# Layer 1's first heads and second batch's queries set beside the last down projections, its third batch's projections moved into step 0

## The chip, the cores and the metric

The kernel runs as one program on one NeuronCore of a Trainium2 chip. TensorE (PE in the profile) multiplies matrices into PSUM, VectorE (DVE), ScalarE (ACT) and GpSimd (POOL) work element by element, and SyncE (SP) issues most of the transfers. Each engine takes its own instructions in the order of the program and meets the others at semaphores. The metric is the device time of one execution in microseconds (us), lower is better.

## The reference

`x` is 16 batches of 256 tokens by 256 features. Two layers follow each other, each an attention over a context and a feed-forward part, and each part is added to `x` behind a gate:

```python
x = x + tanh(g_xattn[0]) * L0_xattn(layernorm(x), ctx, ctx, mask, ...)      # 16 heads of 16 features
x = x + tanh(g_ffn[0])   * L0_ffn(layernorm(x), w_gate, w_up, w_down)       # quantized, 768 wide
x = x + tanh(g_xattn[1]) * L1_xattn(layernorm(x), ctx, ctx, ...)            # 16 heads again, no mask
x = x + tanh(g_ffn[1])   * L1_ffn(layernorm(x), w_router, w_gate, w_up, w_down)   # 32 experts, top 1
```

In an attention, q, k and v are projections (256 by 256) of the normed `x` and of the context; a head's probabilities are softmax(q k / 4), its output is their product with v, and a last projection follows. The down projection of layer 0's feed-forward part is `o @ lpbq_dequant(w_down).T` on quantized activations; it needs a maximum over all tokens first, so all of it comes after all of the gate and up products.

## The kernel before

The program has five stretches: attention of layer 0, its gate and up products, its 16 down projections (one for each batch), attention of layer 1, and the experts. The change touches the seam between the downs and the attention of layer 1.

**An attention layer runs in steps and slots.** Step s is divided into 16 slots (s, k), and every engine's program walks the same list of slots and emits its part of each. Slot (s, k) holds, in this order: head k of batch s in its second pass (`pe_scores_t`, line 363: keys by queries; ACT takes the exponential, line 737); head k of batch s + 1 in its first pass (`pe_scores`, line 339: queries by keys, to find each row's maximum; DVE takes it, `dve_max`, line 1001); and pieces of other batches: every four heads the product with the values (`pe_av`, line 380), for batch s − 1 the transposes of its heads (line 421, slots 5 and 6), of its normed output (line 327, slot 8), its output projection (line 438, slot 10), and for batch s − 2 its transposes for the router (slot 4) and the router (line 456, slot 7).

**The projections of a batch start at a slot that `head_start(b)` names.** From there, at offset 0 PE makes the keys (line 320), at 1 it transposes the normed rows (line 327), at 3 it makes the queries (line 320) and at 13 the values (line 412). A query or key tile leaves PSUM as three bf16 parts. ACT writes a copy and the first part (`act_split`, lines 767 and 770), POOL the remainder (`pool_rest`, line 1478), DVE the second part (`dve_mid`, line 1007), POOL the third (`pool_low`, line 1483). SP then writes the parts into the stacks QS and KS, 6 transfers for a batch's keys and 6 for its queries (`sp_stack`, line 1663); a head's matmuls wait for all 6. In layer 1, `head_start` gives batch 0 slot (-2, 0), batch 1 slot (-2, 10), batch 2 slot (-1, 10), and every later batch b slot (b − 2, 0).

**The maxima** are negated, split into three bf16 parts by POOL for eight heads at a time (`pool_maxima`, lines 1524 to 1530), transposed by PE (`pe_maxima`, line 348), copied by ACT (line 753) and sent by ACT's own queue into rows 96 to 99 of QS (line 757), where the second pass reads them.

**The first 20 slots of layer 1 lie beside the downs.** `early_slots` hands them out behind downs 1 to 12; slot (-2, 11) is the last. The others, from (-2, 12) on, come after all the downs. Down b (`pe_down`, line 590) is 36 matmuls into PSUM bank b % 6; it waits until bank b % 6 was read, and until DVE and ACT have made its input (DVE lines 1299 and 1307, ACT line 921). DVE reads the bank into x2 (line 1387, semaphore `s_x2`) and SP stores it. Behind the downs ACT, POOL, DVE and PE wait for `s_x2` to reach 16, and then POOL fills the constant columns of three value buffers (lines 1458 and 1460), for which ACT's value copy (line 783) waits.

**Other rules at the seam.** First-pass heads alternate between PSUM banks 2 and 3, so head h waits for the maximum of head h − 2. Banks 4 and 5 belong to the value products, banks 6 and 7 to all single jobs in turn (`odd_bank`). `pe_warm` (line 599) multiplies constants and is there for the clock of TensorE; 11 stand in slot (-1, 2). Batch b's rows and context are loaded by SP in slot (b − 3, 2), behind what stands there in SP's queue.

## Time and profile before

| | |
|---|---|
| median of three runs | 1301.46 us (1300.9 to 1302.6) |
| the profiled execution's own time | 1307.5 us |
| its span in the profile | 1306.2 us |
| mean granted clock of TensorE in the span | 0.984 |
| busy share of the span: PE, DVE, ACT, POOL | 94%, 69%, 54%, 37% |
| the chain that ended last | PE 54%, DVE 6%, issue 4%, ACT 3% of the span |

The span is the time from the first to the last recorded instruction. A busy matmul row includes its pipeline's length, so a lone pair of score matmuls reads 0.39 us, and one in a dense sequence lets the next one start 0.22 us after it. A row of a timeline says when a group of equal instructions began, how long it lasted, and in brackets how long the engine idled before it and what ended that. The granted clock is 1.00 where TensorE runs at 2.4 GHz and 0.50 where it runs at 1.2 GHz.

### The profile page before, as it was taken

To read this page: it belongs to the slowest core of one execution; us is meant where nothing else is said; L and a number is where in the kernel's file an instruction comes from. 1 tells how busy PE (TensorE), PEld (TensorE's weight loads), DVE (VectorE), ACT (ScalarE), POOL (GpSimd) and SP (SyncE) were. 2 spreads that over 40 slices of the span, in tenths; PEclk is the share of its full clock that TensorE was granted. 3 is DMA by queue.
4 is the path that set the end of the run, shared out by engine and by line. 5 is a ranking of instruction groups with operands and counts; after the bars stand their busy time and mean duration, and the time that the engine had idled before them with its cause. 6 is when DMAs were issued, how large, how long until landed. Compare 5 with 4: busy or idle time off the path is not lost.

```text
span 1306.2 us, 25224 instructions
## 1 busy us (share of the span) xinstructions
PE 1222.5 (94%) x9297; PEld 861.3 (66%) x9297; DVE 896.4 (69%) x2673; ACT 709.9 (54%) x1194; POOL 480.2 (37%) x675
## 2 busy tenths in 40 slices
PE   6799999999999989999999988999999999889998
PEld 5466666676767654444458765677676776478987
DVE  2687667886687646589999855777868777542333
ACT  1355565555655538889864416566566665522221
POOL 5344334443343100067000433334643643323555
PEclk8899999999999999999999998999999999899999
DMA  5523334233432041000004643355464342137983
GB/s 156 146 71 94 95 96 122 87 89 100 127 91 67 11 130 49 1 1 1 1 1 146 181 126 108 110 153 141 128 174 122 116 138 59 50 136 223 314 202 39
DMA packets 121941, 137.23 MB, mean 105 GB/s; under 512 B 12881, under 2 KB 116427, under 8 KB 121797
## 3 DMA queue, kind: packets, MB, share of 16 engines
q1 hardware_dynamic: 112176, 126.25, 32.7%
q0 software_dynamic: 7296, 8.15, 3.4%
q8 instruction: 74, 1.21, 0.4%
q10 hardware_dynamic: 2346, 1.22, 0.4%
q14 instruction: 49, 0.40, 0.1%
HBM read 58.42 MB, written 27.36 MB: 66 GB/s over the span
## 4 chain that ended last, share of the span: by engine, by line
PE 54%; DVE 6%; issue 4%; ACT 3%; POOL 1%; SPq 1%; ACTq 0%; DMA 0%; POOLq 0%; DVEq 0%
PE PS L576 14%; PE PS L380 5%; PE PS L622 5%; PE PS L363 4%; PE PS L320 4%; PE PS L339 4%; PE PS L590 3%; PE PS L438 2%; PE PS L631 2%; PE PS L412 2%; PE PS L327 2%; PE PS L599 1%; ACT P L737 1%; DVE NM L1001 1%; PE PS L456 1%
## 5 line engine op out<-in xcount | busy, mean ns | idle before, releaser
L737 ACT ACTIVATE P<-PS 128x512 f32<-128x512 f32 x512 | 302.8, 602 | 172.9 <-PE PS L366 100.8
L998 DVE CUSTOM_DVE_ANT_0 MX<-PS,NQ 128x256 bf16<-128x256 f32 x512 | 192.6, 418 | 67.8 <-PE PS L339 67.5
L363 PE MATMUL PS<-QS,KS 99*128 99x256 bf16 x1024 | 227.9, 276 | 8.7 <-ACT P L737 7.6
L1001 DVE TENSOR_REDUCE NM<-PS 128x2 f32<-128x512 f32 x256 | 173.8, 686 | 73.8 <-PE PS L339 70.6
L339 PE MATMUL PS<-KS,QS 96*128 96x256 bf16 x1024 | 199.4, 277 | 24.2 <-DVE NM L998 14.2
L339 PEld LDWEIGHTS PS<-KS,QS 96*128 96x128 bf16 x1024 | 87.3, 98 | 92.2 <-issue 27.8
L380 PE MATMUL PS<-P,V 128*32 128x256 f32 x2048 | 140.6, 393 | 1.5 <-ACT P L737 1.5
L363 PEld LDWEIGHTS PS<-QS,KS 99*128 99x128 bf16 x1024 | 95.4, 99 | 55.7 <-ACT P L737 22.3
L366 PE MATMUL PS<-NK,identb 128*128 128x256 bf16 x512 | 127.9, 274 | 0.0
L576 PE MATMUL PS<-XNT,wup 128*128 128x512 f16 x576 | 124.9, 379 | 0.0
L576 PEld LDWEIGHTS PS<-XNT,wup 128*128 128x128 f16 x576 | 56.2, 98 | 67.4
L380 PEld LDWEIGHTS PS<-P,V 128*32 128x32 f32 x2048 | 54.2, 111 | 51.7 <-issue 27.7
L1590 POOL DMA_INDIRECT out<-YE,IT x40 | 61.6, 1541 | 66.8 <-DVE YE L1410 50.5
L1397 DVE TENSOR_TENSOR HE<-PS,SI 128x320 f32<-128x320 f32 x32 | 15.7, 492 | 80.7 <-PE PS L622 66.2
L783 ACT ACTIVATE V<-PS 128x512 f32<-128x512 f32 x32 | 19.1, 597 | 92.1 <-PE PS L412 78.2
L1524 POOL CAST NP<-NM 128x16 bf16<-128x16 f32 x64 | 17.6, 275 | 132.4 <-DVE NM L998 71.3
L590 PE MATMUL PS<-wdn,G 128*128 128x256 f16 x576 | 65.1, 275 | 0.7 <-DVE G L1307 0.7
L576 PE MATMUL PS<-XNT,wgt 128*128 128x512 f16 x288 | 62.5, 379 | 1.0 <-DVE XNT L1264 1.0
L590 PEld LDWEIGHTS PS<-wdn,G 128*128 128x128 f16 x576 | 56.7, 99 | 8.7 <-DVE G L1307 1.6
L320 PE MATMUL PS<-XNT 128*128 128x256 f32 x256 | 60.7, 380 | 0.4 <-ACT XNT L776 0.4
L1515 POOL TENSOR_TENSOR ST<-ST,mhalf 128x2 f32<-128x2 f32 x32 | 22.4, 700 | 102.6 <-DVE ST L1028 102.4
L366 PEld LDWEIGHTS PS<-NK,identb 128*128 128x128 bf16 x512 | 50.5, 99 | 11.0
(233 smaller groups left out, 2478.5 us busy)
## 6 DMA issues: line engine op xcount, KB each, us to landing
KS<-PP SPq DMA_DIRECT2D x192, 128.0 KB, 3.0
QS<-PP SPq DMA_DIRECT2D x192, 128.0 KB, 2.5
WH<-in_wex SPq DMA_DIRECT2D x16, 768.0 KB
WG<-in_wex SPq DMA_DIRECT2D x10, 768.0 KB
bufd<-bias_row SPq DMA_DIRECT2D x5, 1032.0 KB, 12.2
XE<-bufd SPq DMA_DIRECT2D x32, 129.0 KB
XB<-in_x SPq DMA_DIRECT2D x16, 256.0 KB, 3.0
CT<-in_ctxT SPq DMA_DIRECT2D x16, 256.0 KB, 3.3
```

Source lines behind the costliest of these rows:

```text
L320: ins = tensor.matmul(PS[:, bk, 256 * mt:256 * mt + 256], w[:, k, 128 * mt:128 * mt + 128], src[:, k, :], start=(k == 0), stop=(k == 1))
L339: ins = tensor.matmul(PS[:, bk, 256 * qt:256 * qt + 256], t.QS[b % 3][0:96, h, 128 * qt:128 * qt + 128], t.KS[b % 3][0:96, h, :], start=Tr ...
L363: ins = tensor.matmul(o, t.KS[b % 3][0:99, h, 128 * kt:128 * kt + 128], t.QS[b % 3][0:99, h, :], start=True, stop=(L == 1))
L366: ins = tensor.matmul(o, identb[:, :], t.NK[b % 4][:, kt, :], start=False, stop=True)
L380: ins = tensor.matmul(PS[32 * i:32 * i + 32, ob, 256 * (g % 2):256 * (g % 2) + 256], t.V[b % 3][:, kt, h, :], t.P[h % 8][:, kt, :], start= ...
L576: ins = tensor.matmul(PS[:, 2 * (i % 3) + half, :], w[:, wp, k, 128 * mt:128 * mt + 128], XH[:, k, 1024 * n + 512 * xp:1024 * n + 512 * xp ...
L590: ins = tensor.matmul(PS[:, bk, 256 * tt:256 * tt + 256], GH[:, k, c:c + 128], wdn[:, wp, k, :], start=(j == 0), stop=(j == 17))
L622: ins = tensor.matmul(PS[:, bk, 160 * mt:160 * mt + 160], WG[e % 16][:, i, k, 128 * mt:128 * mt + 128], XET[q % 2][:, k, j, :], start=(k = ...
L737: scalar.activation(t.P[h % 8][:, :, :], PS[:, h % 2, :].rearrange("p (k n) -> p k n", k=2), ACT.Exp).then_inc(s_ex, 1)
L998: ins = vector.tensor_tensor_reduce(t.MX[:, 2 * (h % 2) + qt, :], PS[:, bk, 256 * qt:256 * qt + 256], t.NQ[b % 4][:, qt, :], -1.0, 1.0e30, ...
L1001: ins = vector.tensor_reduce(nm[:, :, h], PS[:, bk, :].rearrange("p (t n) -> p t n", t=2), X, ALU.max, negate=True)
L1590: gpsimd.indirect_dma_start(out=a["out"], out_offset=bass.IndirectOffsetOnAxis(ap=IT[j % 4][:, 0:1], axis=0), in_=YE[j % 4][:, :], in_offs ...
```

## The change

Four things are moved, all at the seam.

1. Heads 0 to 3 of batch 0's first pass stand behind down 13, heads 4 to 7 behind down 14. These eight use PSUM banks 2 to 5 in turn, so head h waits for the maximum of head h − 4. So that banks 2 to 5 are free, downs 12 to 15 alternate between banks 0 and 1. Slots (-1, 0) to (-1, 7) then hold heads 8 to 15, and the maxima of heads 0 to 7 and 8 to 15 are gathered in slots (-1, 2) and (-1, 10).
2. Batch 1's row transpose stands behind down 13, its queries behind down 14, and what ACT, DVE and POOL do with its keys and queries stands behind downs 13 to 15; of its 16 offsets, 1 to 12 are left out of the slots (`beside`). SP's transfers stay where they were.
3. Batch 2's projections start in slot (0, 0) in place of (-1, 10); SP's transfers for them move with them, behind the loads of batch 3's rows and context.
4. The value buffers are prepared one by one, the first behind the downs, the others in slots (-1, 1) and (-1, 4). Three of the 11 warming products are gone, and ACT takes one exponential of a constant behind its last work on the downs, which moves its table load there.

```diff
+def head_start(L, b):
+    if b == 1:
+        return -22
+    return -6 if (L, b) == (0, 2) else 16 * (b - 2)
+def beside(L, b, kk):
+    return (L, b) == (1, 1) and 1 <= kk < 13
+AHEAD = {13: range(0, 4), 14: range(4, 8)}
+def scores_at(L, s, k):
+    if not 0 <= s + 1 < NB:
+        return ()
+    if (L, s) == (1, -1):
+        return (8 + k,) if k < 8 else ()
+    return (k,)
+def score_bank(L, b, h):
+    return 2 + h % (4 if (L, b) == (1, 0) and h < 8 else 2)
...
+def down_bank(b):
+    return (b % 6, b - 5) if b < 12 else (b % 2, {12: 7, 13: 8}.get(b, b - 1))
...
-            pe.wait_ge(s_mx, i - 1)
-            bk = 2 + h % 2
+            pe.wait_ge(s_mx, i - (3 if (L, b) == (1, 0) and h < 8 else 1))
+            bk = score_bank(L, b, h)
...
                 if (L, s, k) == (1, -1, 2):
-                    pe_warm(5, 11)
-                pe_scores(L, s + 1, k)
...
+                    pe_warm(5, 8)
+                for h in scores_at(L, s, k):
+                    pe_scores(L, s + 1, h)
+            for b, hh in maxima_at(L, s, k, 10, 2):
+                pe_maxima(L, b, hh)
+            for b, kk in heads_at(L, s, k):
+                if beside(L, b, kk):
+                    continue
...
                 pe_down(b)
                 for s, k in early.get(b, ()):
                     pe_slot(1, s, k)
+                if b == 13:
+                    pe_xn(1, 1)
+                if b == 14:
+                    pe_queries(1, 1)
+                for h in AHEAD.get(b, ()):
+                    pe_scores(1, 0, h)
...
+                if b == 13:
+                    act_xt(1, 1)
+                if b == 14:
+                    act_split(1, 1, 1)
+
+            scalar.activation(gates[:, 1:2], gates[:, 0:1], ACT.Exp)
             act.wait_ge(s_x2, NB)
...
                 for s, k in early.get(b, ()):
                     dve_slot(1, s, k)
+                if b == 13:
+                    dve_mid(1, 1, 0)
+                for h in AHEAD.get(b, ()):
+                    dve_max(1, 0, h)
+                if b == 15:
+                    dve_mid(1, 1, 1)
...
             for found in early_slots().values():
                 for s, k in found:
                     pool_slot(1, s, k)
+            pool_low(1, 1, 0)
+            pool_rest(1, 1, 1)
+            pool_low(1, 1, 1)
+            pool_maxima(1, 0, 0)
             pool.wait_ge(s_x2, NB)
-            pool_values(1)
+            pool_values(1, 0)
...
             for s, k in late_slots():
                 pool_slot(1, s, k)
+                if s == -1 and k in (1, 4):
+                    pool_values(1, 1 + k // 4)
```

PE's queue from downs 9 to 12 to the first transposes of maxima, before. XNT holds the projections' inputs and weights here, QS_116 and KS_117 are batch 0's stacks; the rows of line 339 count two matmuls for a head.

```order
L590 MATMUL PS<-wdn,G 128x256 x144
L320 MATMUL PS<-XNT 128x256 x4
L327 MATMUL PS<-ident,XNT 128x128 x4
L590 MATMUL PS<-wdn,G 128x256 x108
L412 MATMUL PS<-XNT 128x256 x4
L320 MATMUL PS<-XNT 128x256 x4
L339 MATMUL PS<-KS_117,QS_116 128x256 x4
L599 MATMUL PS<-ident,ones 128x128 x11
L339 MATMUL PS<-KS_117,QS_116 128x256 x12
L412 MATMUL PS<-XNT 128x256 x4
L339 MATMUL PS<-KS_117,QS_116 128x256 x6
L348 MATMUL PS<-identb,NP 24x128 x2
```

The same place in the change, from down 13 on; line 635 is a down, 371 a transpose of rows, 364 keys or queries, 383 the first pass, 456 values, 644 warming, 392 the maxima.

```order
L635 MATMUL PS<-wdn,G 128x256 x36
L371 MATMUL PS<-ident,XNT 128x128 x4
L383 MATMUL PS<-KS_117,QS_116 128x256 x8
L635 MATMUL PS<-wdn,G 128x256 x36
L364 MATMUL PS<-XNT 128x256 x4
L383 MATMUL PS<-KS_117,QS_116 128x256 x8
L635 MATMUL PS<-wdn,G 128x256 x36
L456 MATMUL PS<-XNT 128x256 x4
L383 MATMUL PS<-KS_117,QS_116 128x256 x4
L644 MATMUL PS<-ident,ones 128x128 x8
L383 MATMUL PS<-KS_117,QS_116 128x256 x2
L392 MATMUL PS<-identb,NP 24x128 x2
```

The transpose and the queries of batch 1 and eight heads moved in between the last three downs.

PE's queue from the values of batch 1 into step 0, before; line 363 is the second pass, QS_94 and KS_96 are batch 1's stacks.

```order
L412 MATMUL PS<-XNT 128x256 x4
L339 MATMUL PS<-KS_117,QS_116 128x256 x6
L348 MATMUL PS<-identb,NP 24x128 x2
L320 MATMUL PS<-XNT 128x256 x4
L339 MATMUL PS<-KS_117,QS_116 128x256 x2
L327 MATMUL PS<-ident,XNT 128x128 x4
L339 MATMUL PS<-KS_117,QS_116 128x256 x4
L320 MATMUL PS<-XNT 128x256 x4
L339 MATMUL PS<-KS_117,QS_116 128x256 x4
L363 MATMUL PS<-QS_116,KS_117 128x256 x2
L339 MATMUL PS<-KS_96,QS_94 128x256 x2
```

The same place in the change; line 407 is the second pass.

```order
L456 MATMUL PS<-XNT 128x256 x4
L392 MATMUL PS<-identb,NP 24x128 x2
L407 MATMUL PS<-QS_116,KS_117 128x256 x2
L383 MATMUL PS<-KS_96,QS_94 128x256 x2
L364 MATMUL PS<-XNT 128x256 x4
L407 MATMUL PS<-QS_116,KS_117 128x256 x2
L383 MATMUL PS<-KS_96,QS_94 128x256 x2
L371 MATMUL PS<-ident,XNT 128x128 x4
L407 MATMUL PS<-QS_116,KS_117 128x256 x2
L383 MATMUL PS<-KS_96,QS_94 128x256 x2
```

Batch 2's keys, transpose and queries moved from between batch 0's last heads to behind batch 1's first ones.

DVE's queue from down 12's evacuation on, before; ST_20 belongs to batch 2's norm, NM_114 holds batch 0's maxima.

```order
L1387 SCALAR_TENSOR_TENSOR XNT<-PS,sc,XNT 128x512 x3
L1419 MEMSET CN 128x32
L1007 CAST PP_19<-XNT 128x512
L1007 CAST PP_18<-XNT 128x512
L1001 TENSOR_REDUCE NM_114<-PS 128x2 x8
L1018 BN_STATS ST_20<-XNT 128x6 x2
L1001 TENSOR_REDUCE NM_114<-PS 128x2
```

The same place in the change, from down 14's evacuation on; line 1446 is a down's evacuation, 1064 the second part of batch 1's queries, 1058 a maximum, NM_118 batch 0's and NM_119 batch 1's maxima, lines 1075 to 1088 batch 2's norm.

```order
L1446 SCALAR_TENSOR_TENSOR XNT<-PS,sc,XNT 128x512
L1058 TENSOR_REDUCE NM_118<-PS 128x2 x4
L1446 SCALAR_TENSOR_TENSOR XNT<-PS,sc,XNT 128x512
L1064 CAST PP_18<-XNT 128x512
L1484 MEMSET CN 128x32
L1058 TENSOR_REDUCE NM_118<-PS 128x2 x8
L1075 BN_STATS ST_20<-XNT 128x6 x2
L1081 BN_AGGR ST_20<-ST_20 128x2 x2
L1084 TENSOR_SCALAR ST_20<-ST_20 128x2
L1085 TENSOR_SCALAR ST_20<-ST_20 128x2
L1088 TENSOR_SCALAR XNT<-XNT,ST_20 128x256 x2
L1058 TENSOR_REDUCE NM_119<-PS 128x2 x3
```

Eight maxima moved between the evacuations, and batch 2's norm, which stood among batch 0's maxima, now stands between batch 0's last and batch 1's first.

## Rows read from the trace of the kernel before

**Rows 1.** Busy time by stretch: columns are bounds, length, engines, clock, DMA share.
```profile
749.00:762.90 13.90, 13.05 (x110) 11.06 (x108) 3.21 (x4) 1.97 (x2) 0.32 (x2) 0.92 0.30 95
783.40:804.20 20.80, 16.91 (x126) 9.16 (x124) 12.42 (x26) 11.60 (x22) 6.30 (x13) 0.84 0.39 110
```
**Rows 2.** Timeline of PE over the last seven downs.
```profile
727.86 15.88 PE L590 MATMUL PS<-wdn,G 128*128 128x256 f16 x144
743.58 1.89 PE L320 MATMUL PS<-XNT 128*128 128x256 f32 x8
748.12 1.09 PE L327 MATMUL PS<-ident,XNT 128*128 128x128 f32 x4 [2.65 <-DVE XNT L1031]
749.00 13.05 PE L590 MATMUL PS<-wdn,G 128*128 128x256 f16 x108
762.89 1.99 PE L412 MATMUL PS<-XNT 128*128 128x256 f32 x8 [0.85 <-DVE XNT L1387]
```
**Rows 3.** The chain of waits, columns start, length, what.
```profile
720.20 1.73 PE PS L320 x8
721.92 0.44 PE PS L327 x4
...
797.17 0.22 PE PS L339 x2
```
**Rows 4.** Timeline of DVE behind downs 13 to 15.
```profile
754.22 0.75 DVE L1387 SCALAR_TENSOR_TENSOR XNT<-PS,sc,XNT 128x512 f32<-128x512 f32 x1 [2.02 <-PE PS L590]
...
769.00 0.43 DVE L1007 CAST PP<-XNT 128x512 bf16<-128x512 f32 x1 [5.30 <-POOL XNT L1478]
769.34 4.87 DVE L1001 TENSOR_REDUCE NM<-PS 128x2 f32<-128x512 f32 x8
774.75 0.75 DVE L1018 BATCH_NORM_STATS2 ST<-XNT 128x6 f32<-128x256 f32 x2 [0.54 <-DMA XNT<-x2d]
```
**Rows 5.** Timeline of SP's queue: stacks of batches 0 and 1, context of batch 2.
```profile
742.83 1.86 SPq L1663 DMA_DIRECT2D QS<-PP  x3
...
763.85 4.10 SPq L1663 DMA_DIRECT2D KS<-PP  x6
767.99 3.85 SPq L1663 DMA_DIRECT2D QS<-PP  x6
...
772.59 0.44 SPq L1651 DMA_DIRECT2D XNT<-in_ctxT  x1
```
**Rows 6.** DMA issues of 767.9:771.87 and 772.5:773.1, last column us to landing.
```profile
QS<-PP SPq DMA_DIRECT2D x6, 128.0 KB, 2.5
...
XNT<-in_ctxT SPq DMA_DIRECT2D x1, 256.0 KB, 3.0
```
**Rows 7.** Timeline of PE, slot (0, 2) to the first head of step 1.
```profile
787.86 0.28 PE L348 MATMUL PS<-identb,NP 128*24 128x128 bf16 x2 [1.23 <-POOL NP L1530]
788.08 0.39 PE L363 MATMUL PS<-QS,KS 99*128 99x256 bf16 x2
...
804.25 0.38 PE L363 MATMUL PS<-QS,KS 99*128 99x256 bf16 x2
```
**Rows 8.** Timeline of ACT ahead of its first exponential of layer 1.
```profile
783.59 1.28 ACT L737 ACT_TABLE_LOAD   x1
```
**Rows 9.** Timeline of PE in step 4, and the first head of step 5.
```profile
873.80 1.89 PE L320 MATMUL PS<-XNT 128*128 128x256 f32 x8
...
876.50 1.07 PE L380 MATMUL PS<-P,V 128*32 128x256 f32 x16
...
878.26 0.39 PE L363 MATMUL PS<-QS,KS 99*128 99x256 bf16 x2
...
884.77 1.08 PE L456 MATMUL PS<-WR,XMT 128*128 128x32 f32 x8
...
888.85 1.99 PE L438 MATMUL PS<-XNT,ONT 128*128 128x256 f32 x8
...
896.47 0.38 PE L363 MATMUL PS<-QS,KS 99*128 99x256 bf16 x2 [0.39 <-ACT P L737]
```

More of the change, by code:

```diff
@@ L69, in uses, with maxima_at, heads_at @@
     return L * len(range(b % k, NB, k)) + b // k + 1
-def head_start(b):
-    return {1: -22, 2: -6}.get(b, 16 * (b - 2))
-def heads_at(s, k):
+def head_start(L, b):
[13 more added lines that the diff above has]
+    return 2 + h % (4 if (L, b) == (1, 0) and h < 8 else 2)
+def maxima_at(L, s, k, first, second):
+    found = []
+    if 0 <= s < NB and k == second and (L, s) != (1, 0):
+        found.append((s, 1))
+    if (L, s) == (1, -1):
+        if k in (second, first):
+            found.append((0, int(k == first)))
+    elif 0 <= s + 1 < NB and k == first:
+        found.append((s + 1, 0))
+    return found
+def down_bank(b):
+    return (b % 6, b - 5) if b < 12 else (b % 2, {12: 7, 13: 8}.get(b, b - 1))
+def heads_at(L, s, k):
     found = []
     for b in range(max(s, 0), min(s + 4, NB)):
-        kk = 16 * s + k - head_start(b)
+        kk = 16 * s + k - head_start(L, b)
         if 0 <= kk < 16:
@@ L154, in late_tiles @@
             t.RD = tile(m, "RD", [128, 2, H], F32)
+            t.NT = [tile(m, f"NT{i}", [24, 256], BF16) for i in range(2)]
+            t.QS[0], t.KS[0] = stack("QS0"), stack("KS0")
             t.NM = [tile(m, f"NM{i}", [128, 2, H], F32) for i in range(2)]
-            t.QS[0], t.KS[0] = stack("QS0"), stack("KS0")
             t.NR = tile(m, "NR", [128, 2, 8], F32)
             t.NP = tile(m, "NP", [128, 2, 3, 8], BF16)
-            t.NT = [tile(m, f"NT{i}", [24, 256], BF16) for i in range(2)]
             if L == 0:
@@ L477, in pe_slot @@
                 if (L, s, k) == (1, -1, 2):
-                    pe_warm(5, 11)
-                pe_scores(L, s + 1, k)
-            if 0 <= s < NB and k == 2:
-                pe_maxima(L, s, 1)
-            if 0 <= s + 1 < NB and k == 10:
-                pe_maxima(L, s + 1, 0)
-            for b, kk in heads_at(s, k):
+                    pe_warm(5, 8)
[6 more added lines that the diff above has]
+                    continue
                 if kk == 0:
@@ L581, in pe_down @@
         def pe_down(b):
-            bk = b % 6
+            bk, read = down_bank(b)
             pe.wait_ge(s_dl, b + 2 if b else 1)
-            pe.wait_ge(s_x2, b - 5)
+            pe.wait_ge(s_x2, read)
             for tt in range(2):
@@ L779, in act_values @@
             n, t = L * NB + b, TL[L]
-            act.wait_ge(s_iv, L + 1)
+            act.wait_ge(s_iv, 3 * L + min(b, 2) + 1)
             act.wait_ge(s_ah, 4 * (n - 2))
@@ L828, in act_slot @@
                 act_exp(L, s, k)
-            if 0 <= s < NB and k == 2:
-                act_maxima(L, s, 1)
-            if 0 <= s + 1 < NB and k == 10:
-                act_maxima(L, s + 1, 0)
+            for b, hh in maxima_at(L, s, k, 10, 2):
+                act_maxima(L, b, hh)
             if 0 <= s < NB and k == 12:
                 act_heads(L, s, 0)
-            for b, kk in heads_at(s, k):
+            for b, kk in heads_at(L, s, k):
+                if beside(L, b, kk):
+                    continue
                 if kk == 0:
@@ L991, in dve_max @@
             i = 16 * n + h
-            nm, bk = t.NM[b % 2], 2 + h % 2
+            nm, bk = t.NM[b % 2], score_bank(L, b, h)
             dve.wait_ge(s_np, 2 * (n - 1))
@@ L1197, in dve_slot @@
         def dve_slot(L, s, k):
-            if 0 <= s + 1 < NB:
-                dve_max(L, s + 1, k)
-            for b, kk in heads_at(s, k):
+            for h in scores_at(L, s, k):
+                dve_max(L, s + 1, h)
+            for b, kk in heads_at(L, s, k):
+                if beside(L, b, kk):
+                    continue
                 if kk == 2:
@@ L1386, in dve_ffn @@
                 dve.wait_ge(d_xd[b % 3], 16 * uses(0, b, 3))
-                vector.scalar_tensor_tensor(XD[b % 3], PS[:, b % 6, :].rearrange("p (t n) -> p t n", t=2), col(FS), XD[b % 3],
+                vector.scalar_tensor_tensor(XD[b % 3], PS[:, down_bank(b)[0], :].rearrange("p (t n) -> p t n", t=2), col(FS), XD[b % 3],
                                             ALU.mult, ALU.add).then_inc(s_x2, 1)
@@ L1453, in pool_biases, with pool_values @@
             ins.then_inc(s_tgb, 1)
-        def pool_values(L):
-            for i in range(3):
-                gpsimd.memset(TL[L].V[i][:, :, :, 16:32], 0.0).then_inc(*pool.tick())
-                pool.wait_ge(*pool.last())
-                ins = gpsimd.memset(TL[L].V[i][:, :, :, 16:17], 1.0)
-            ins.then_inc(s_iv, 1)
+        def pool_values(L, i):
+            gpsimd.memset(TL[L].V[i][:, :, :, 16:32], 0.0).then_inc(*pool.tick())
+            pool.wait_ge(*pool.last())
+            gpsimd.memset(TL[L].V[i][:, :, :, 16:17], 1.0).then_inc(s_iv, 1)
         def pool_gate_int(c):
@@ L1560, in pool_slot @@
         def pool_slot(L, s, k):
-            if 0 <= s < NB and k == 0:
-                pool_maxima(L, s, 1)
-            if 0 <= s + 1 < NB and k == 8:
-                pool_maxima(L, s + 1, 0)
-            for b, kk in heads_at(s, k):
+            for b, hh in maxima_at(L, s, k, 8, 0):
+                if (L, b, hh) != (1, 0, 0):
+                    pool_maxima(L, b, hh)
+            for b, kk in heads_at(L, s, k):
+                if beside(L, b, kk):
+                    continue
                 if kk in (0, 3):
@@ L1600, in pool_program @@
                 if (s, k) == (-2, 2):
-                    pool_values(0)
+                    for i in range(3):
+                        pool_values(0, i)
             gpsimd.memset(bias_row[:, :, :].rearrange("p i n -> p (i n)")[:, 0:D + 2], 0.0).then_inc(s_z, 1)
@@ L1719, in sp_slot @@
                     sp_load_mask(s + 3)
-            for b, kk in heads_at(s, k):
+            for b, kk in heads_at(L, s, k):
                 for part in range(3):
```

## The prediction

> **What bounds the kernel now.** I read the views in this order: the table by stretch, PE's timeline over the seam, then the timelines of the engines that PE waits for. The table says first that TensorE does not run at full clock at the seam: 0.92 over the last three downs and 0.84 over step 0 [rows 1]. PE's timeline says why the first of these happens: behind batch 1's keys (743.58) PE stands 2.65 us for DVE's norm of batch 1, and the next down starts at half clock [rows 2]. From the last down on the seam is a relay. `s_x2` reaches 16 when PE starts batch 0's values, at 762.89. The first head of step 1 comes at 804.25 [rows 7], 41.4 us later, and in between PE waits in two ways. First it is paced by the maxima, which start only at 769.34, because DVE's queue has the second part of batch 1's queries ahead of them, and DVE stands there 5.30 us for POOL's remainder; eight maxima then take 4.87 us [rows 4]. Second, in slot (0, 2) it stands 1.23 us for POOL's split of the maxima of heads 8 to 15 [rows 7], which in POOL's queue came behind batch 2's keys and queries. Beside this relay SP writes the twelve stack transfers of batch 1 from 763.85 to 771.84, and only then asks for batch 2's rows and context [rows 5]. Nothing waits for that queue's end except DVE's norm of batch 2, at 774.75 [rows 4].
>
> **Removed from the seam, part one: up to the last down.** With the transpose behind down 13, PE's 2.65 us wait is gone: batch 1's rows are normed at 748.12 at the latest, when the transpose ran [rows 2], and down 13 ends later than that. Keys end at 743.58 + 1.73 = 745.31 [rows 2, 3]. Four downs take 743.58 − 727.86 = 15.72, so one takes 3.93 [rows 2]. In between now stand a transpose of 0.44, queries of 1.73 and eight heads of 0.22, 1.76 [rows 3]. So PE ends the downs at 745.31 + 11.79 + 0.44 + 1.73 + 1.76 = 761.03. The step to the values is the 0.85 that PE waited for the last evacuation [rows 2], which gives 761.88 in place of 762.89: **1.0 us** earlier. The added 3.9 us thus cost less than the wait and the half clock that go.
>
> Covers on this part: the eight maxima, 4.87 us, stand between evacuations that are a down and four heads apart, twice some 5 to 6 us; an evacuation takes 0.75 [rows 4], so there is room of over a microsecond each time. The heads need batch 0's stack: its last three transfers are issued from 742.83 to 744.69 and land 2.5 us behind [rows 5, 6], at 747.2, while PE comes to head 0 at 745.31 + 3.93 + 0.44 = 749.7. That is 2.5 us of slack. The bank rule costs nothing as long as down 14 finds down 12 evacuated, which a whole down and four heads separate. ACT's table load of 1.28 us [rows 8] falls under down 15, where ACT has nothing else; before it stood ahead of the first exponential, and PE's wait there was ended by POOL, so I give it nothing.
>
> **Part two: from the last down to step 0.** PE now has 1.73 of values, two heads, eight warming products, six heads, another 1.73 of values and two small transposes. A warming product is two passes of a length as in the transposes, 0.44 / 4 = 0.11 [rows 3], so eight take 1.8; six heads at the pace of the maxima, 4.87 / 8 = 0.61 [rows 4], take 3.7; with 0.4 for the first two heads and 0.4 for the small ones it is 9.8 less what overlaps, and PE is through at about 771. DVE's maxima need no second part ahead of them any more except one that POOL finished beside down 15. But SP's queue is as it was: the same twelve transfers behind the same `s_x2`, now 1.0 earlier. Batch 1's queries, issued from 767.99 to 771.84, land 2.5 behind the last issue at about 771.2 [rows 5, 6], so at 772.7 with the shift; head 0 of batch 1 waits for that. Batch 2's context is issued at 772.59 and lands 3.0 later [rows 5, 6], 774.6 with the shift, and the keys that now stand in slot (0, 0) wait for it. **So the wait for DVE becomes a wait for SP's queue**, some 3.5 us of nearly idle PE from 771 to 774.6. In step 4 it is 878.26 − 873.80 = 4.46 from the keys to slot 3 [rows 9]; the value product of the batch before (1.07 as printed, 1.00 as the next may start) and a transpose of maxima (0.22, 787.86 to 788.08 [rows 7]) are not there in step 0, so 3.24 remain, and slot (0, 3) starts at 777.85 in place of 788.08 [rows 7].
>
> One more queue could be later: DVE does batch 2's norm ahead of batch 1's first maximum, and it starts with the landing at 774.75 − 1.0 = 773.75 [rows 4]. PE asks for that maximum in slot (0, 2), at about 777.4. The norm is hidden if it and one maximum of 0.61 take no more than 3.65; each microsecond above that is lost. Its first piece is 0.75 [rows 4]; I take it as hidden.
>
> **Part three: step 0 with batch 2's projections in it.** From slot (4, 3) to step 5 it is 896.47 − 878.26 = 18.21 [rows 9]. Step 0 lacks four transposes of 0.44 [rows 3], the router's 1.08 and the output's 1.99 as printed [rows 9]; a printed group is 0.16 longer than the time until the next may start (1.89 against 1.73 [rows 2, 3]), so these are 0.92 and 1.83. That is 4.51, and 13.70 remain. Step 1 starts at 777.85 + 13.70 = 791.55, where it started at 804.25: **12.7 us** earlier. Here the queries of batch 2 are paid on the path, and the values of batch 2, but not batch 1's heads, since these are in both.
>
> **The clock.** What the long wait does is not in the trace of before; the nearest row is the 2.65 us wait at 748, behind which the transpose took 749.00 − 748.12 = 0.88 for 0.44, and the first down until 754.22, 5.2 for 3.93 [rows 2 to 4]: 0.44 + 1.27 = 1.7 lost. The bounds are nothing, if the clock stays, and the loss of step 0 before, (1 − 0.84) × 20.8 = 3.3 [rows 1]. PE's wait here is of the length of the former, so I take **1.7**. In the Trainium skill, TensorE: Matmul & The Clock Gate, section HAM oscillation, says that matmuls which stop again and again for a transfer come back cold after each stop. By this rule both stops, for the queries and for the context, would be paid, 3.4 in place of 1.7, near the upper bound; the fall at 748 agrees with the rule for a single stop.
>
> **The sum.** 12.7 − 1.7 = 11.0 us less. Steps 1 to 15 and the experts are left as they are and are shifted whole. The profiled execution's own 1307.5 (span 1306.2) becomes 1296.5; it lies 6.0 above the median of the runs, so the median goes from 1301.46 to **1290.5**. A measurement of this kernel tells 0.2%, 2.6 us, from no change.
>
> **The rivals.**
> - *The clock stays up.* PE has a few matmuls in the wait, and may come through it at full clock. Then 12.7, 1288.8. For it: two dense pieces, the values before the wait and the keys behind it, frame it closely. Chance 0.18.
> - *The clock falls for longer, or step 0 keeps its old pace.* Before, slots 3 to 15 took 804.25 − 788.08 = 16.17 [rows 7] without the queries; with 1.73 they take 17.90, and step 1 starts at 795.75, 8.5 earlier: 1293.0. For it speaks the 0.84 [rows 1]; against it that step 0 then stood 1.23 for POOL, which is gone. Chance 0.22.
> - *DVE stands again for POOL.* In slots (0, 2) and (0, 5) DVE has the second parts of batch 2 ahead of batch 1's maxima, as it had at 769.00. If the 5.30 us of that wait [rows 4] come back once, 11.0 − 5.3 = 5.7 remain: 1295.8. Against it: later steps hold the same order, and step 4 shows 0.39 us of waiting for ACT at its end [rows 9]. Chance 0.12.
> - *Nothing reaches the end*, because the experts are bound by loads of weights that do not shift: 1301.5. Against it: the chain that ended last is PE's for more than half of the span. Chance 0.04.
> - *Slower: the heads hold up the downs.* Head 0 stands in PE's queue ahead of down 14, so if batch 0's stack lands later than 749.7, the two downs, `s_x2` and all of SP's queue move with it, one for one. From 2.5 us of lateness on it costs, and the gain is gone from 2.5 + 11.0 = 13.5 us on; with 17 us it would be 1305. The stack landed at 747.2, and nothing ahead of it in SP's queue changes. Chance 0.03.
>
> **How the numbers follow.** The forecast itself has 0.41. Faster by over 0.2%: 0.41 + 0.18 + 0.22 + 0.12 = 0.93; within 0.2%: 0.04; slower: 0.03. The likeliest case alone lies between 1289 and 1292. The range goes from 1287.5, a little below the case with the clock up, to 1296.0, which takes in the pace of old and DVE's wait for POOL, and leaves out under 2 in 10.
>
> **What the profile after would show.** PE: no idle time between batch 1's keys and down 13, the downs evenly 4 us apart at clock 1.00, the values of batch 0 about 1.0 us earlier than 762.9. Then two waits of PE in slot (0, 0), ended by the transfer of QS and by the context, the keys at about 774.6, slot (0, 3) near 778, step 1 between 791.5 and 794, and one short stretch of half clock in step 0. DVE: no wait for POOL ahead of batch 0's maxima, and batch 2's norm standing for its rows. The prediction is wrong if PE's wait in slot (0, 0) is ended by something else than these transfers, if step 0 from slot 3 on takes more than 16 us, or if the last down ends later than at 762.

## The result, and the profile after

| | before | after |
|---|---|---|
| median of 20 executions each | 1301.53 us (1299.57 to 1308.61) | 1297.68 us (1295.59 to 1302.21) |
| ratio, after to before | | 0.9965, interval 0.9955 to 0.9975 |
| own time and span of the profiled execution | 1307.5, 1306.2 us | 1297.8, 1296.4 us |

The change is faster by 3.9 us. The prediction was 11.0 less, with a range of 1287.5 to 1296.0: the sign was right, the size was not.

Up to slot (0, 3) the seam did nearly what was forecast; step 0 from there on did not. PE's timeline over the last downs and the slots behind them:

```profile
745.54 1.89 PE L364 MATMUL PS<-XNT 128*128 128x256 f32 x8
747.27 4.09 PE L635 MATMUL PS<-wdn,G 128*128 128x256 f16 x36
751.20 0.60 PE L371 MATMUL PS<-ident,XNT 128*128 128x128 f32 x4
751.64 1.04 PE L383 MATMUL PS<-KS,QS 96*128 96x256 bf16 x8
752.51 4.10 PE L635 MATMUL PS<-wdn,G 128*128 128x256 f16 x36
756.45 1.89 PE L364 MATMUL PS<-XNT 128*128 128x256 f32 x8
758.17 1.04 PE L383 MATMUL PS<-KS,QS 96*128 96x256 bf16 x8
759.05 4.10 PE L635 MATMUL PS<-wdn,G 128*128 128x256 f16 x36
763.99 1.99 PE L456 MATMUL PS<-XNT 128*128 128x256 f32 x8 [0.84 <-DVE XNT L1446]
...
773.62 0.39 PE L407 MATMUL PS<-QS,KS 99*128 99x256 bf16 x2
774.81 0.39 PE L383 MATMUL PS<-KS,QS 96*128 96x256 bf16 x2 [0.80 <-DMA QS<-PP]
777.00 1.97 PE L364 MATMUL PS<-XNT 128*128 128x256 f32 x8 [1.80 <-DMA XNT<-in_ctxT]
...
780.64 0.39 PE L407 MATMUL PS<-QS,KS 99*128 99x256 bf16 x2 [0.35 <-ACT P L788]
...
786.89 0.39 PE L383 MATMUL PS<-KS,QS 96*128 96x256 bf16 x2 [0.32 <-DVE NM L1058]
...
790.99 0.39 PE L383 MATMUL PS<-KS,QS 96*128 96x256 bf16 x2 [0.62 <-DVE NM L1058]
```

Against [rows 2]: no idle time between batch 1's keys (745.54) and down 13, and the values 0.84 behind the last evacuation. Against [rows 7]: slot (0, 0) begins at 773.62, and PE stands in it twice, for QS and for the context, both of SP's queue. Slot (0, 3) begins at 780.64, step 1 at 796.18, 8.1 earlier than before, although the first down started 2.0 us later here (689.84 for 687.88). From slot (0, 3) to step 1 that is 15.5, where the prediction had 13.7. The granted clock by stretch, as in [rows 1]; the last row is the end of layer 1's attention:

```profile
751.00:764.00 13.00, 12.16 (x105) 10.58 (x102) 8.27 (x14) 3.17 (x5) 2.33 (x3) 1.00 0.31 100
...
689.80:796.20 106.40, 99.59 (x827) 81.67 (x828) 83.50 (x121) 42.94 (x56) 32.75 (x39) 1.00 0.53 154
1121.40:1175.80 54.40, 45.51 (x384) 36.80 (x383) 19.90 (x71) 15.41 (x33) 12.26 (x17) 0.94 0.35 119
```

The whole seam is at full clock in this execution, where one short stretch of half clock in step 0 was forecast. DVE, against [rows 4]:

```profile
768.47 3.68 DVE L1058 TENSOR_REDUCE NM<-PS 128x2 f32<-128x512 f32 x6 [0.86 <-PE PS L383]
776.12 0.75 DVE L1075 BATCH_NORM_STATS2 ST<-XNT 128x6 f32<-128x256 f32 x2 [3.98 <-DMA XNT<-x2d]
...
781.49 0.43 DVE L1064 CAST PP<-XNT 128x512 bf16<-128x512 f32 x1 [0.47 <-POOL XNT L1541]
```

Its 5.30 us wait for POOL ahead of the maxima is gone; the same kind of wait is 0.47 in slot (0, 2). Batch 2's norm now stands 3.98 for its rows. SP's queue, against [rows 5]:

```profile
764.94 4.13 SPq L1734 DMA_DIRECT2D KS<-PP  x6
769.12 3.85 SPq L1734 DMA_DIRECT2D QS<-PP  x6
773.01 0.60 SPq L1715 DMA_DIRECT2D XNT<-x2d  x1
773.71 0.45 SPq L1722 DMA_DIRECT2D XNT<-in_ctxT  x1
```

ACT's table load, now ahead of the values, against [rows 8]:

```profile
759.48 1.28 ACT L1032 ACT_TABLE_LOAD   x1
```

SP's queue is the old one: QS still lands 2.5 us behind its issue, and the context 3.2 for the 3.0 of [rows 6].

**Where the time went, by executions.** The table cuts each execution at four instructions of PE, found in its timeline: the first down, batch 0's values, slot (0, 3), step 1; then step 13. "Half clock at" gives where TensorE was granted 1.2 GHz, from the records of the clock, between 150 us and the experts. The three columns in front of "seam" add up to it, within rounding.

| execution | own time | to first down | to values | to (0, 3) | to step 1 | seam | to step 13 | to the end | half clock at |
|---|---|---|---|---|---|---|---|---|---|
| before, profiled first | 1307.5 | 687.9 | 75.0 | 25.2 | 16.2 | 116.4 | 281.8 | 220.2 | 748, 789, 1123, 1137 |
| before, 2nd | 1300.0 | 685.7 | 72.3 | 26.7 | 16.0 | 115.0 | 281.9 | 216.2 | 768, 785 |
| before, 3rd | 1303.1 | 689.3 | 72.4 | 25.5 | 16.1 | 113.9 | 281.5 | 217.1 | 474, 788, 1132 |
| before, 4th | 1301.7 | 687.4 | 72.3 | 25.6 | 15.6 | 113.5 | 281.8 | 217.7 | 785, 1133, 1160 |
| before, 5th | 1302.1 | 687.3 | 72.2 | 25.4 | 16.0 | 113.6 | 282.3 | 217.7 | 785, 1133 |
| after, profiled first | 1297.8 | 689.8 | 74.1 | 16.6 | 15.5 | 106.3 | 281.5 | 218.7 | 471, 1126 |
| after, 2nd | 1299.4 | 688.4 | 74.1 | 16.4 | 15.5 | 106.1 | 281.2 | 222.2 | 470, 1125, 1176 |
| after, 3rd | 1297.5 | 687.5 | 74.1 | 17.7 | 15.5 | 107.4 | 281.6 | 219.6 | 775, 1127, 1174 |
| after, 4th | 1297.8 | 687.9 | 74.1 | 17.8 | 15.5 | 107.5 | 281.5 | 219.5 | 775, 1127, 1175 |

The seam is 106.8 on the mean of the four after, 114.0 on the mean of the four later ones before: 7.2 less. From step 13 to the end it is 220.0 against 217.2, 2.8 more, in code that the change leaves alone; four of the five executions of before and all four of the changed kernel have half clock there, in stretches that differ.

### The profile page after: what moved, and what is told of

Read it like the earlier page. It is cut to its first block, busy times and chain, and to the rows that moved or that the text cites. A ratio compares the mean times of both kernels' runs of the same rounds, so it can differ in the third digit from the quotient of the medians.

```text
span 1296.4 us, 25218 instructions
## 1 busy us (share of the span) xinstructions
PE 1217.3 (94%) x9291; PEld 861.2 (66%) x9291; DVE 894.7 (69%) x2673; ACT 710.1 (55%) x1195; POOL 480.8 (37%) x675
## 4 chain that ended last, share of the span: by engine, by line
PE 55%; DVE 5%; issue 3%; ACT 2%; POOL 1%; SPq 1%; DMA 1%; ACTq 0%; POOLq 0%; DVEq 0%
PE PS L621 14%; PE PS L667 5%; PE PS L424 5%; PE PS L364 5%; PE PS L635 4%; PE PS L407 4%; PE PS L383 4%; PE PS L482 2%; PE PS L676 2%; PE PS L456 2%; PE PS L371 2%; DVE NM L1058 1%; ACT P L788 1%; PE PS L465 1%; PE PS L500 1%
## 5 line engine op out<-in xcount | busy, mean ns | idle before, releaser
L1587 POOL CAST NP<-NM 128x16 bf16<-128x16 f32 x64 | 17.7, 277 | 124.1 <-DVE NM L1055 71.3
```

## The experiments

**Both kernels again, without an edit.** This asks whether the seam on which the sum rests is typical.

> The kernel before, unchanged, once more. Seam means the time from the first down to the first second-pass head of step 1: 116.3 us in the profile of before, of which 10.2 us at half clock, and 106.3 us in the profile after, none of it at half clock. Theory A: the profiled execution of before was an untypical one, and the falls of the clock in its seam do not come in most executions. Then this profile shows a seam of 111 to 113 us with at most one short fall and a time near 1301.5. Theory B: the falls come each time and the seam of before is always near 116, so the change's 10 us are real in every execution and are lost in another place. Then this profile shows 116 again with half clock near 748 and 789. Ratio to before 1.000 either way.

> The changed kernel, unchanged, a second look. Both theories: a seam near 106 us; theory A allows a fall of the clock in the seam's wait for the transfers, of 1 to 2 us, in some executions.

> A third look at the kernel before. Two looks had 10.2 us of half clock in the seam, at different places, and seams of 116.3 and 114.9. Theory C, which now stands in place of A and B: the seam of before is about 111.3 us without falls of the clock, 5 us over the changed kernel's 106.3, and what the falls add to it (0 to 5 us) is paid by both kernels on the mean, in one place or another, as their mean granted clocks are the same (0.9860 and 0.9854). Then this seam lies between 111 and 117, and comes out of 111.3 by half of its time at half clock.

Timed beside itself the kernel before gives 1.0006 (0.9988 to 1.0023), and its third profiled execution took 1303.1; the second of the changed one 1299.4. The second execution of before fits neither theory: its seam is 115.0, with half clock at 768 and 785. The third, 113.9, lies in the span that theory C gave. PE's wait ahead of down 13 in the second execution of before:

```profile
741.42 1.89 PE L320 MATMUL PS<-XNT 128*128 128x256 f32 x8
744.76 0.63 PE L327 MATMUL PS<-ident,XNT 128*128 128x128 f32 x4 [1.44 <-DVE XNT L1031]
745.22 2.02 PE L590 MATMUL PS<-wdn,G 128*128 128x256 f16 x17
```

It is 1.44 in place of 2.65, the transpose takes 0.63 as printed in place of 1.09, and the down runs at full clock. In the first profiled execution DVE had stood 0.75 us for a load of SP's, ahead of an evacuation that comes before the norm in its queue; the second and third executions have no such wait. So 2.65 and the half clock behind it are not typical: one of the five executions of before has them. (They do come back: the profiled execution of part three alone, below, has the same 2.65, behind a wait of DVE's for the same load, and half clock at 748.6.) The half clock in step 0 is typical: all five executions of before have it, from 785 to 789, at slot (0, 3).

**Transpose alone.** The kernel before, with batch 1's transpose and its copy behind down 13.

```diff
                 for s, k in early.get(b, ()):
                     pe_slot(1, s, k)
+                if b == 13:
+                    pe_xn(1, 1)
...
-                if kk == 1:
+                if kk == 1 and (L, b) != (1, 1):
                     pe_xn(L, b)
...
```

> The kernel before with one thing of the change: batch 1's row transpose, and ACT's copy of it, stand behind down 13 in place of ahead of down 13. Theory of the prediction: the wait of 2.65 us and the half clock behind it belong to this place and go, so that from the first down to the values it is 75.02 - 2.65 - 1.7 = 70.7 and 4.3 less than in the kernel before. Rival: that was one execution's chance. Two other executions of the kernel before stood 1.44 and 1.50 at this place, with no fall of the clock behind it, and had 72.30 and 72.35 from the first down to the values; then 1.4 to 1.5 go, to 70.9, 1.4 less than these. The length is the same for both, what the kernel before is measured by differs: in both cases no wait for the norm of batch 1 is left, and the seam keeps all else (the first to the third slot of step 0 and the step itself as before). The time can't be told from the kernel before's (0.1 to 0.3%).

70.7 from the first down to the values, and no wait for the norm. That is 1.6 less than in four of the five executions of before, and 4.3 less only than in the profiled one: the rival holds. Its time, 1307.6, has half clock at 471, 771, 785, 1133 and 1184 in it, and says nothing of the edit.

**The clock kept up in the kernel before.** Warming products ahead of batch 1's transpose and in slots (0, 1) and (0, 2).

```diff
+            if (L, s, k) in ((1, 0, 1), (1, 0, 2)):
+                pe_warm(5, 4 * k - 1)
...
+                    if (L, b) == (1, 1):
+                        pe.wait_ge(s_x2, 12)
+                        pe_warm(5, 11)
                     pe_xn(L, b)
```

> The kernel before with warming products in PE's two waits: 11 ahead of batch 1's row transpose, 3 and 7 in slots (0, 1) and (0, 2). PE has no long idle time left at the seam, so its clock stays up. Theory A: 0 to 2 us faster than before (ratio 0.998 to 1.000), seam 111 to 113. Theory B: 4 to 5 us faster (ratio about 0.9965), the same as the change brought.

1.0014 (0.9999 to 1.0029): nothing gained, less than either theory said, and the seam of its profile is 114.0. Step 0 from slot (0, 3) is at full clock (busy time by stretch, granted clock third from the end):

```profile
786.50:800.30 13.80, 11.89 (x111) 6.96 (x111) 9.00 (x20) 8.37 (x17) 2.80 (x6) 1.00 0.33 98
```

The same stretch of the kernel before, 5th execution:

```profile
784.90:800.80 15.90, 14.73 (x112) 8.28 (x110) 9.23 (x20) 8.43 (x17) 2.79 (x6) 0.79 0.34 101
```

13.8 for 15.9: half clock costs 2.1 there. What that saves is spent in the same execution: the products lengthen the way to slot (0, 3), 27.0 us from the values for 25.4, and half clock stands at 770 instead. But this execution gives the number that the prediction lacked: the old step 0 takes 13.8 at full clock, without the queries.

**Part three alone, and the change without it.**

```diff
-    return {1: -22, 2: -6}.get(b, 16 * (b - 2))
+    if b == 1:
+        return -22
+    return -6 if (L, b) == (0, 2) else 16 * (b - 2)
...
```

> The kernel before with only batch 2's projections moved from slot (-1, 10) to slot (0, 0). The prediction's own reading: PE's wait for POOL's split of the maxima in slot (0, 2) goes and step 0 starts some 4 us earlier, since 4 us of matmuls and their stalls leave the stretch ahead of it, and step 0 from slot 3 grows by 1.7: seam 1 to 3 us shorter than before, ratio 0.998 to 0.999. Rival: the moved work costs in step 0 what it saved ahead of it; ratio 1.000.

```diff
-    return -6 if (L, b) == (0, 2) else 16 * (b - 2)
+    return -6 if b == 2 else 16 * (b - 2)
```

> The changed kernel with batch 2's projections back at slot (-1, 10). Its keys then wait for the context of batch 2 ahead of step 0 (landing 12.9 us behind the last down's values), and with the transpose, the queries and ACT's copies behind them step 0 starts at about 782 in place of 773.6, slot (0, 3) at about 784.5 in place of 780.6; step 0 from there is 1.7 shorter: seam 108 to 109, about 2 us slower than the change, ratio to before 0.998. Rival: moving the projections is worth nothing by itself, as it was in the kernel before (1.0018), and the ratio is 0.9965 or lower.

The first is 1.0018 (1.0005 to 1.0032), the second 0.9995 (0.9978 to 1.0012): neither half gains, where the first was expected at 0.998 to 0.999 and the second at 0.998. Alone, part three leaves the values to slot (0, 3) at 25.2, as before, in a profile with half clock at 772.5 and 782.7 in that stretch: PE's first-pass heads still wait there for DVE and its maxima. Its queries then come on top. Without part three PE has batch 2's projections ahead of step 0, and stands there for the context (PE's timeline):

```profile
776.93 2.65 PE L364 MATMUL PS<-XNT 128*128 128x256 f32 x8 [3.56 <-DMA XNT<-in_ctxT]
781.33 3.72 PE L364 MATMUL PS<-XNT 128*128 128x256 f32 x8 [0.90 <-ACT XNT L827]
```

The queries at 781.33 take 3.72 for 1.97: half clock. Values to slot (0, 3): 25.2 in place of 16.6, and a seam of 114.8 where 108 to 109 was expected.

**SP's queue: loads earlier, then stacks too.** On the changed kernel, first only batch 2's rows and context ahead of and between batch 1's stacks; then also the stacks beside the downs (value buffer 0 and KS1 come first among layer 1's buffers in memory, so that KS1 is free early; the context's load is issued behind the downs, and the second part of batch 1's queries is made behind down 14).

```diff
+            if (L, s, k) == (1, -2, 12):
+                sp_load_rows(1, 2)
+            if (L, s, k) == (1, -2, 14):
+                sp_load_ctx(1, 2)
...
```

> The changed kernel with SP's two loads of batch 2 moved: its rows ahead of batch 1's stack transfers, its context between those of the keys and those of the queries. In the profile after, PE waits in slot (0, 0) 0.80 us for batch 1's queries and then 1.80 us for batch 2's context. If SP's queue bounds the start of step 0, the second wait goes, the first grows by the 0.5 us of one more issue ahead of it, and slot (0, 3) comes 1 to 2 us earlier: seam near 105 against 106.3, ratio to before 0.9955 where the change alone gave 0.9965. Rival: DVE and ACT pace these slots, and nothing is gained: 0.9965.

```diff
+                if b == 14:
+                    sp_load_rows(1, 2)
+                if b in (13, 14):
+                    for part in range(3):
+                        sp_stack(1, 1, b - 13, part)
...
-                if b == 15:
+                if b == 14:
                     dve_mid(1, 1, 1)
...
```

> The changed kernel with the stack transfers of batch 1 moved beside the last downs (keys behind down 13, queries behind down 14), batch 2's rows loaded there too, its context right behind the last down, and DVE's second part of batch 1's queries ahead of the last evacuation; two stacks change places in memory with a value buffer so that they do not lie on what the downs still read. If SP's queue is what PE waits for in slot (0, 0), both waits (0.80 and 1.80 us) go, and with DVE's norm out of the way slot (0, 3) comes 3 to 4 us earlier: seam 102.5 to 103.5, ratio to before about 0.994. Rival: the head of step 0 is paced by DVE and ACT, and the seam stays at 105 or more; or the transfers hold up the stores of the downs and the last down ends later.

Loads alone: 0.9947 (0.9924 to 0.9971), not to be told from the change's 0.9965. PE now waits once, longer, and the keys behind it run at half clock (PE's timeline, slot (0, 0)):

```profile
776.23 0.61 PE L383 MATMUL PS<-KS,QS 96*128 96x256 bf16 x2 [4.32 <-DMA QS<-PP]
776.63 3.62 PE L364 MATMUL PS<-XNT 128*128 128x256 f32 x8
```

The context's load is issued right ahead of QS here, and QS lands 3.7 behind its issue (median of the six) in place of 2.5. The seam of this profile is 110.1, where 105 was expected. With the stacks beside the downs both waits are gone (the same slots):

```profile
770.62 0.27 PE L398 MATMUL PS<-identb,NP 128*24 128x128 bf16 x2 [0.28 <-POOL NP L1599]
770.83 0.39 PE L413 MATMUL PS<-QS,KS 99*128 99x256 bf16 x2
771.06 0.38 PE L389 MATMUL PS<-KS,QS 96*128 96x256 bf16 x2
771.28 1.89 PE L370 MATMUL PS<-XNT 128*128 128x256 f32 x8
...
774.84 0.39 PE L413 MATMUL PS<-QS,KS 99*128 99x256 bf16 x2 [0.35 <-ACT P L794]
```

Values to slot (0, 3): 13.6 for 16.6, the seam 103.3, and 0.9907 (0.9880 to 0.9935), median 1291.75. Its interval lies wholly below that of the change. That PE's waits in slot (0, 0) are those for SP's queue is shown by this: taken away, they are worth 3.0 us in the seam.

**The same again, and without part three.** The second edit is that of the change without part three.

> The version with the stacks beside the downs once more, word for word, beside the two that build on it. If its gain over the changed kernel is the 3.0 us that the profile shows between slot (-1, 0) and (0, 3), the ratio to the kernel before is 0.9965 less 0.0023, 0.994; if the first measurement (0.9907) stands, it is 0.991, and then more than the waits for SP's queue must have gone with it: executions with less half clock, as in its profile, whose only stretches of half clock after the start lay at 142.9.

> The version with the stacks beside the downs, with the third batch's projections back at slot (-1, 10), as before the change. There, PE's keys of batch 2 stand ahead of step 0, and its queries, and the two remainders in POOL and the two second parts in DVE, come ahead of batch 1's first maxima. Theory Q, only the queue of SP made the moved projections worth something (undone in the change alone they gave the 4 us back, since their keys wait for a context that SP asks for behind twelve stacks): with rows and context early and SP's queue empty, the place of the projections no longer matters, 0.992 of the kernel before or within 0.15% of the version with the stacks. Rival R, the place itself is worth it: PE's transposed maxima wait for POOL behind the remainders again (1.2 us and more at slot (0, 2)) and PE's seam gets longer by 3 us or more: 0.9935 or above, and slower than the version with the stacks by 0.2 to 0.4%.

Again 0.9915 (0.9892 to 0.9937), median 1291.97, and in the profile the same 103.3 at the seam. Its ratio is 0.0050 below the change's, some 6.5 us, where the seam alone gives 106.8 − 103.3 = 3.5. Less half clock goes with the rest: the mean granted clock is 0.988 over its 12 executions and 0.985 over 20 of the change, though the two were timed in different batches of runs. The profiled execution of the repetition has 222.5 us from step 13 to the end; busy time and granted clock at the end of the attention:

```profile
1115.70:1167.70 52.00, 44.62 (x362) 35.63 (x363) 20.19 (x72) 15.33 (x32) 12.75 (x17) 0.90 0.29 104
```

The same stretch of the first profiled execution of this version, with 216.3 to the end:

```profile
1115.70:1167.70 52.00, 43.04 (x384) 35.20 (x385) 19.86 (x71) 15.45 (x33) 12.32 (x17) 1.00 0.37 125
```

Without part three it is 0.9984 (0.9969 to 0.9999), slower than the version with the stacks by 0.7%: rival R, and by more than it said. With SP's queue empty the place of batch 2's projections still decides. The wait is not the one that R named, of PE's transposed maxima for POOL: DVE stands 2.57 us for POOL's remainder of batch 2's queries, ahead of batch 1's maxima, and PE then stands for DVE and for ACT (PE's timeline, slots (0, 0) to (0, 3)):

```profile
776.17 1.97 PE L370 MATMUL PS<-XNT 128*128 128x256 f32 x8 [1.32 <-ACT XNT L833]
...
779.81 0.39 PE L413 MATMUL PS<-QS,KS 99*128 99x256 bf16 x2 [0.79 <-ACT P L794]
781.93 0.61 PE L389 MATMUL PS<-KS,QS 96*128 96x256 bf16 x2 [1.73 <-DVE NM L1064]
```

**What paces step 0.** On the version with the stacks, filling products in step 0.

```diff
+                if (L, s) == (1, 0) and k in (6, 8, 12):
+                    pe_warm(5, {6: 2, 8: 3, 12: 3}[k])
```

> The version with the stacks beside the downs, with eight more warming products of 0.12 us (2.62 for 22 of them) in step 0: two in slot (0, 6), three in (0, 8), three in (0, 12), each ahead of the first-pass head. In that version's trace step 0 took 15.51 from slot (0, 3) to (1, 0), and PE stood 0.32 and 0.62 us for DVE's maxima ahead of the heads in (0, 8) and (0, 12). Theory P, step 0 is as long as PE's own work in it, as the prediction took it when it subtracted PE's work from step 4: the products add their 0.95 us, 16.5. Theory H, step 0 is set by the hand-overs between PE and the engines that read its banks: the products fill idle time, the waits of 0.32 and 0.62 go, and (0, 3) to (1, 0) stays within 0.3 of 15.51. Only the profile can tell, 0.95 us is 0.07% of the time. A stretch of half clock within step 0 would spoil the look.

The expectation counted too little: a product is two passes, so eight of them are 0.61 + 0.83 + 0.83 as printed, some 1.8 us. In this one execution they lengthen the stretch by 0.3, from 15.54 to 15.87, and the waits for DVE in front of the heads are gone; those for ACT are left (PE's timeline):

```profile
788.06 0.39 PE L413 MATMUL PS<-QS,KS 99*128 99x256 bf16 x2 [0.28 <-ACT P L796]
792.83 0.38 PE L413 MATMUL PS<-QS,KS 99*128 99x256 bf16 x2 [0.45 <-ACT P L796]
```

Theory H: step 0 is set by hand-overs with DVE and ACT, and has room for 1.5 us of PE's work.

**Where half clock lies, in two more executions of each kernel.** No edit.

> The changed kernel, third look. Theory E, the seam stays clear of half clock and other places pay: 106.0 to 106.4 from the first down to step 1, and stretches of half clock near 470 or 1125. Theory M, the seam has it too in part of the executions: a stretch of 6.8 us behind PE's wait for the queries, and 109 to 111.

> The changed kernel, fourth look; as the third. With both theories the mean granted clock is 0.982 to 0.988 and the time 1295 to 1302.

> The kernel before, fourth look. All three looks so far had a stretch of 6.8 us that begins at slot (0, 3), within 1 us. If that is the kernel's own and no chance, it is here too, with 15.9 to 16.2 us from slot (0, 3) to step 1 (13.8 where added warming products kept it away), and the seam is 113.8 or more; if it is chance, one of the two looks is without it, at 111 to 112.

> The kernel before, fifth look; as the fourth. PE's wait for the norm of batch 1 ahead of down 13 is 1.4 to 1.5 us if the 2.65 of the profiled execution was chance.

Both theories hold in part. Near 1126 all four executions of the changed kernel have half clock (E). Two of four have it in the seam too (M), but at 107.4 and 107.5, less than M said. The third execution of the changed kernel:

```profile
772.35 0.39 PE L383 MATMUL PS<-KS,QS 96*128 96x256 bf16 x2 [0.68 <-DMA QS<-PP]
774.45 3.26 PE L364 MATMUL PS<-XNT 128*128 128x256 f32 x8 [1.71 <-DMA XNT<-in_ctxT]
```

The waits are those of the first profiled execution within 0.12 us, and yet the keys take 3.26 here and 1.97 there. Both executions of the kernel before have half clock in step 0, seams of 113.5 and 113.6, and waits of 1.46 and 1.32 ahead of down 13.

## Why the prediction missed

The moves took effect where the prediction said, and the waits went from DVE to SP's queue; the amount was 11.0 where 3.9 came. Three steps of the sum failed: the base that it was taken from, the price of step 0, and the shift of all that comes behind. The traces account for the difference as follows.

1. **The base of the sum: 2.4 us.** The sum was made on the seam of one execution, 116.4, and then taken off the median of all. The other four have 114.0 on the mean. That the two executions profiled first differ by 9.7, near the 11.0, is in part luck: the first of before lay 6.0 over its median. Part one is the clearest: it priced a wait of 2.65 and 1.7 of half clock, 4.4 together, against 3.9 us of transpose, queries and heads between the downs, and called it a gain of 1.0. In the other executions the wait is 1.3 to 1.5 with no half clock, and the way to the values became 1.8 us longer, 74.1 for 72.3. The length that it forecast, 74.0, was met.
2. **Part three: 1.4 us short, together with the smaller terms.** From slot (0, 3) to step 1 the prediction took step 4 less PE's missing work, 13.7; it is 15.5. The old step 0 takes 13.8 at full clock, and 13.8 + 1.73 for the queries is 15.5: the rival "step 0 keeps its old pace" named this mechanism, with a price of 17.9 because its base, 16.2, held half clock. Taking PE's work out of a step doesn't take its time out, as the filling products show. Slot (0, 3) came 0.6 to 0.8 later than forecast, counted from the first down, in executions without half clock. By luck the clock made up for part of this: the 1.7 charged for it were 0 in two executions and some 1.3 in two. In sum the seam became 106.8 where 105.4 was forecast.
3. **"Steps 1 to 15 and the experts are shifted whole": 2.8 us.** In these traces they weren't: from step 13 to the end the four of the changed kernel take 2.8 more, with half clock near 1126 and 1175. That the change is the cause is not shown, and the other profiles speak against it. This length follows its half clock from execution to execution: 216.2 to 216.8 in the four traces that have none at the end of the attention, the second of before among them, and 222.1 to 222.5 in the four with the most of it. Over all profiled executions here it is 218.9 on the mean of ten that contain the change, whole or with an edit, and 218.8 on the mean of eight that do not. So the 2.8 may be chance of the four.
4. **The remaining 0.6** are the stretch to the first down, 1.0 longer on the mean because two of the four executions had half clock near 470, ahead of everything that was changed, and 0.4 gained between steps 1 and 13.

11.0 − 2.4 − 1.4 − 2.8 − 0.6 = 3.8, for a measured 3.9. Four and five traces are few; the terms are means of those.

The half clock is the weak point of the account. In the seam it went from 8.2 us on the mean of five traces to 1.7 on that of four. The mean granted clock of the whole program shows no such gain: 0.985 over 79 executions of the kernel before, 0.985 over 20 of the changed one. But 6.5 us of half clock are only 0.0025 of it, and the kernel before itself has means from 0.9835 to 0.9862 in its three larger batches of runs, so this comparison can't decide. An estimate without half clock: the seam before is 72.3 + 25.4 + 13.9 = 111.6, with the step 0 of the warming run, and after it is 106.2. These 5.4 lie inside the interval of the measured gain, 3.3 to 5.9 us; the seam's whole 7.2 do not. That fits a gain by the moved work alone, with the half clock paid in other places, but no run here shows it.

What was met: PE's waits in slot (0, 0) by QS and the context; no idle time ahead of down 13, and the downs at clock 1.00; DVE's norm standing for its rows; the wait for POOL, 5.30 as a rival, at 0.47; ACT's table load under down 15. The heads did not hold up the downs. The last down ended behind 762, which the prediction named as a sign against itself, but by the 2.0 us by which the downs had begun later.

In the Trainium skill, TensorE: Matmul & The Clock Gate, section HAM oscillation, a kernel that stops for a transfer in each turn of its loop starts cold after each stop. The version with early loads agrees (one stop of 4.32, keys of 3.62). Of the changed kernel's two stops the traces show a cold start behind the second in two executions and behind none in the other two, so paying for both, 3.4, would have been too much.

**What stays open:** why the seam's 7.2 us became 3.9 in the medians, and whether the longer end of the four traces of the changed kernel has to do with the change. No instruction is moved at that place, and the runs do not separate an effect of the earlier start from chance. The version with the stacks shows the end both without half clock (216.3) and with it (222.5).

## What to carry to other kernels

Before a wait or a stretch of half clock is counted as gain, look whether it stands in a second and third execution, and take the sum off the median only with lengths that are typical. When work is moved out of a step that several engines pace, price the step by its own old length at full clock plus what is added, not by another step less what PE no longer does. Don't book a stretch of half clock that is removed at one place before the whole program's time shows it: warming products that kept step 0 at full clock gained nothing here (1.0014), and of the change's 7.2 us at the seam 3.9 came. The version that also emptied SP's queue paid in full: 10.7 us at the seam, 11.7 and 10.6 in the medians against the kernel before timed beside it.

## What the runs showed of the hardware

- The kernel before took 1299.4 to 1310.9 us in 79 executions, and places with half clock move between executions, near 471 too, ahead of all that was changed. The difference of two kernels' single traces was 9.7 us where the medians differ by 3.9.
- Behind two waits of 0.80 and 1.80 us, whose ends lie 2.2 us apart, the clock stayed at 2.4 GHz in one execution, and behind nearly the same two, 0.68 and 1.71, it was 1.2 GHz in another (the keys 1.97 and 3.26 us).
- Six QS transfers of 128 KB landed 3.7 us behind their issue (median) with the context's load of 256 KB issued right ahead of them, and 2.5 without.
